# Gating rows inside the experts, with TensorE reading the values at register addresses

## The diff under test

Each token's row in SBUF gets a 129th column, into which GpSimd copies the raw score of the choice at hand before each round of scatters, so the score travels with the row. In the experts, ScalarE takes the sigmoid of that column, and VectorE multiplies by it when it moves the finished rows out of PSUM, which ScalarE did before without a factor. VectorE and ScalarE copy only the keys, two slots each; TensorE loads the four expert numbers of a group into registers itself and reads the values from where they lie. The first layer adds the four rows in pairs with one 256-wide addition per tile, and TensorE adds the two halves while it transposes them. The gather ring has twelve tiles.

```diff
+        token_rows = sb("token_rows", [P, TILES * (D + 1)])
+        xrow = token_rows[:].rearrange("p (t d) -> p t d", d=D + 1)
...
-        Xs0 = [nc.dram_tensor(f"Xs0_{h}", (S0 * P, D), FP32).ap() for h in range(HALVES)]
+        Xs0 = [nc.dram_tensor(f"Xs0_{h}", (S0 * P, D + 1), FP32).ap() for h in range(HALVES)]
...
+                            if k:
+                                pool.wait_ge(sem(f"sorted0_{h}_{q}"), 16 * TBH * k)
+                            mine = slice(h * TH + q * TBH, h * TH + (q + 1) * TBH)
+                            pool.tensor_copy(xrow[:, mine, D], top8_0[:, mine, k]).then_inc(sem("gate_column"), 1)
+                            pool.wait_ge(sem("gate_column"), (h * K0 + k) * 2 + q + 1)
...
-        RING0 = TILES // K0
+        RING0 = 12
...
-            slots_of = {"dve": (0, 3), "act": (3, 4)}
+            slots_of = {"dve": (0, 2), "act": (2, 4)}
...
-                        last = copy(pair_now[:, r % 4, j, :], arena[:, bass.ds(e * (2 * D), 2 * D)])
+                        last = copy(up_now[:, r % 4, j, :], arena[:, bass.ds(e * (2 * D), D)])
...
                 def down(n, r):
+                    if half is not None:
+                        _, chosen = nc.values_load_multi_w_load_instructions(row[0:1, bass.ds(n * G, G)], engines=[mybir.EngineType.PE],
+                                                                             min_val=0, max_val=E0 - 1)
                     pe.wait_ge(s("hidden"), n + 1)
...
-                            last = pe.matmul(dst, hidden[:, r % 2, j * FB + f, :], down_now[:, r % 4, j * FB + f, :],
+                            values = down_now[:, r % 4, j * FB + f, :] if half is None else arena[:, bass.ds(chosen[j] * (2 * D) + D, D)]
+                            last = pe.matmul(dst, hidden[:, r % 2, j * FB + f, :], values,
...
+                    act.activation(gate_now[:, r % 4, :], rows_in[:, r % 4, :, D], ACT.Sigmoid).then_inc(s("gate_now"), 1)
...
+                def scaled_out(n, r, stored_before):
+                    dve.wait_ge(s("down"), n + 1)
+                    dve.wait_ge(s("gate_now"), n + 1)
+                    if stored_before is not None:
+                        dve.wait_ge(s(f"stored{r % 4}"), stored_before)
+                    dve.tensor_tensor(rows_out[:, r % 4, :, :], PS[4 + r % 2][:].rearrange("p (s d) -> p s d", s=BL),
+                                      gate_now[:, r % 4, :].unsqueeze(2).broadcast_to([P, BL, D]), ALU.mult).then_inc(s("rows_out"), 1)
...
-                        last = pe.transpose(PS[7][:, j * P:(j + 1) * P], summed[:, b % 2, j, :], ident)
+                        for i in range(2):
+                            last = pe.matmul(PS[7][:, j * P:(j + 1) * P], pairs[:, b % 2, j, i, :], ident, is_transpose=True, start=(i == 0), stop=(i == 1))
...
-                def gate_rows(b, first):
...
+                def add_pairs(b, first):
+                    if b >= 2 and first == 0:
+                        dve.wait_ge(s("turned"), b - 1)
+                    for j in (first, first + 1):
+                        t = b * TPB + j
+                        dve.wait_ge(sem(f"got0_{t % RING0}"), 16 * K0 * (t // RING0 + 1))
+                        rows4 = four_rows(t)
+                        dve.tensor_tensor(pairs[:, b % 2, j], rows4[:, 0:2], rows4[:, 2:4], ALU.add).then_inc(s("pair"), 1)
```

More of the change, by code:

```diff
@@ L90, in program @@
                    ("stage_done", "stage_go", "plain_in", "cleared0", "cleared1", "cleared2", "zeroed", "experts0_in", "experts2_in",
-                    "toeplitz0", "toeplitz1", "places0_0", "places0_1", "xtok_ready", "rows_stored", *(f"natural{i}" for i in range(5)),
+                    "toeplitz0", "toeplitz1", "places0_0", "places0_1", "xtok_ready", "rows_stored", "gate_column", *(f"natural{i}" for i in range(5)),
                     *(f"x_in{i}" for i in range(B)),
-                    "sorted0_0", "sorted0_1", "sorted2", *(f"got0_{i}" for i in range(8)), *(f"got2_{i}" for i in range(4)))}
+                    *(f"sorted0_{h}_{q}" for h in range(2) for q in range(2)), "sorted2", *(f"got0_{i}" for i in range(12)), *(f"got2_{i}" for i in range(4)))}
         of_stage = [ctx.enter_context(nc.semaphore(f"of_stage_{i}")) for i in range(80)]
@@ L109, in program @@
         xn = sb("xn", [P, N])
-        xtok = sb("xtok", [P, TILES, D])
+        token_rows = sb("token_rows", [P, TILES * (D + 1)])
+        xtok = token_rows[:, 0:TILES * D].rearrange("p (t d) -> p t d", d=D)
+        xrow = token_rows[:].rearrange("p (t d) -> p t d", d=D + 1)
         arena = sb("arena", [P, 16384])
@@ L205, in program @@
         work = sb("work", [P, 8192])
-        zero = arena[:, 15360:16384].rearrange("p (t d) -> p t d", d=D)
+        zero = arena[:, 16384 - 8 * (D + 1):16384]
         centred = work[:, 0:3 * T].rearrange("p (r n) -> p r n", r=3)
@@ L542, in program @@
         top8_0 = sb("top8_0", [P, TILES, 8])
-        gates0 = sb("gates0", [P, TILES, 8])
         idx8_0 = ctx.enter_context(nc.sbuf_tensor("idx8_0", [P, TILES, 8], U32))
@@ L579, in sp_prog @@
                 for b in range(B):
-                    sp.dma_start(xtok[:, tiles_of(b), :], A["L0_attn_x"][b].rearrange("(t p) d -> p t d", p=P)).then_inc(sem(f"x_in{b}"), 16)
+                    sp.dma_start(xrow[:, tiles_of(b), 0:D], A["L0_attn_x"][b].rearrange("(t p) d -> p t d", p=P)).then_inc(sem(f"x_in{b}"), 16)
                 for d, src in plain[0:3]:
@@ L585, in sp_prog @@
                     for i in range(N_CLEAR0):
-                        sp.dma_start(Xs0[h][i * 8 * P:(i + 1) * 8 * P, :].rearrange("(t p) d -> p t d", p=P), zero).then_inc(sem(f"cleared{h}"), 16)
+                        sp.dma_start(Xs0[h][i * 8 * P:(i + 1) * 8 * P, :].rearrange("(t p) d -> p t d", p=P), zero.rearrange("p (t d) -> p t d", d=D + 1)).then_inc(sem(f"cleared{h}"), 16)
                 for d, src in plain[3:]:
@@ L589, in sp_prog @@
                 for i in range(N_CLEAR2):
-                    sp.dma_start(Xs2[i * 4 * P:(i + 1) * 4 * P, :].rearrange("(t p) d -> p t d", p=P), zero[:, 0:4, :]).then_inc(sem("cleared2"), 16)
+                    sp.dma_start(Xs2[i * 4 * P:(i + 1) * 4 * P, :].rearrange("(t p) d -> p t d", p=P), zero[:, 0:4 * D].rearrange("p (t d) -> p t d", d=D)).then_inc(sem("cleared2"), 16)
                 for h in range(HALVES):
@@ L616, in turn_x @@
                     for t in range(TPB):
-                        last = pe.transpose(XT[:, t * P:(t + 1) * P], xtok[:, b * TPB + t, :], ident)
+                        last = pe.transpose(XT[:, t * P:(t + 1) * P], xrow[:, b * TPB + t, 0:D], ident)
                     last.then_inc(s("x_turned"), 1)
@@ L745, in tokens @@
                     act.wait_ge(s("xn_turned"), b + 1)
-                    act.activation(xtok[:, tiles_of(b), :], XN[:].rearrange("p (t d) -> p t d", d=D), ACT.Copy).then_inc(sem("xtok_ready"), 1)
+                    act.activation(xrow[:, tiles_of(b), 0:D], XN[:].rearrange("p (t d) -> p t d", d=D), ACT.Copy).then_inc(sem("xtok_ready"), 1)
                 def copy_scores(b):
@@ L776, in act_prog @@
                     act.activation(positions1[:, q], POS[q][:], ACT.Copy).then_inc(s("positions1"), 1)
-                act.wait_ge(s("top8"), TILES)
-                act.activation(gates0[:], top8_0[:], ACT.Sigmoid)
             def pick(dve, h, k):
@@ L904, in pool_prog @@
                             pool.wait_ge(sem(f"places0_{h}"), 2 * k + q + 1)
-                            for t in range(h * TH + q * TBH, h * TH + (q + 1) * TBH):
+                            if k:
[3 more added lines that the diff above has]
+                            pool.wait_ge(sem("gate_column"), (h * K0 + k) * 2 + q + 1)
+                            for t in range(mine.start, mine.stop):
                                 pool.indirect_dma_start(out=Xs0[h], out_offset=bass.IndirectOffsetOnAxis(ap=place0[k][:, t:t + 1], axis=0),
-                                                        in_=xtok[:, t, :], in_offset=None).then_inc(sem(f"sorted0_{h}"), 16)
+                                                        in_=xrow[:, t, :], in_offset=None).then_inc(sem(f"sorted0_{h}_{q}"), 16)
                 for h in range(HALVES):
-                    pool.wait_ge(sem(f"sorted0_{h}"), 16 * TH * K0)
+                    for q in range(2):
+                        pool.wait_ge(sem(f"sorted0_{h}_{q}"), 16 * TBH * K0)
             return pe_prog, act_prog, dve_prog, pool_prog, sp_prog, pick
@@ L1113, in program, with four_rows @@
         BL = 4
-        got0 = xtok[:].rearrange("p (r k) d -> p r k d", k=K0)
-        RING0 = TILES // K0
+        RING0 = 12
+        more_rows = sb("more_rows", [P, (RING0 - TILES // K0) * K0 * D])
+        def four_rows(t):
+            r = t % RING0
+            buf, r = (token_rows, r) if r < TILES // K0 else (more_rows, r - TILES // K0)
+            return buf[:, r * K0 * D:(r + 1) * K0 * D].rearrange("p (k d) -> p k d", k=K0)
         def fetch_rows(pool, t):
```

(57 more changed lines are left out.)

## The computation

```python
logits = xf @ expert_sel.T
sel = jax.nn.sigmoid(logits)
sel_val, sel_idx = jax.lax.top_k(sel, N_HEADS)          # N_HEADS = 4
gates = zeros(N, n_experts).at[arange(N)[:, None], sel_idx].set(sel_val)
h = jnp.einsum('nd,kde->nke', xf, keys)                 # 64 experts, 128 x 128 keys
scores = jax.nn.relu(h) * gates[:, :, None]
out = jnp.einsum('nke,kev->nv', scores, values)         # 128 x 128 values
```

## The kernel as it stood

| stretch, us | what runs | PE busy | DVE busy | ACT busy | POOL busy | granted PE clock | DMA share |
|---|---|---|---|---|---|---|---|
| 217 to 304 | experts, first half | 76.65 | 41.72 | 49.20 | 0.00 | 0.93 | 0.67 |
| 304 to 389 | experts, second half | 77.02 | 43.66 | 49.59 | 30.53 | 0.95 | 0.77 |
| 400 to 600 | first layer | 150.52 | 139.49 | 106.09 | 94.28 | 0.78 | 0.13 |

### Profiler output for the unedited kernel

One profiled execution on the slowest core, in us unless ns is written; L12 is line 12 of the kernel. 1 busy time (PEld: TensorE's weight loads), 2 busy tenths in 40 slices (PEclk: granted clock), 3 DMA queues, 4 the chain that ended last, 5 costly groups with the idle time before them and its releaser, 6 DMA issues.

```text
span 1197.9 us, 18721 instructions
## 1 busy us (share of the span) xinstructions
PE 941.0 (79%) x5336; PEld 678.5 (57%) x5338; DVE 749.5 (63%) x1934; ACT 443.8 (37%) x857; POOL 486.8 (41%) x547
## 2 busy tenths in 40 slices
PE   6747687699699387788694688999487888888886
PEld 5523333699689155446461455998263787774342
DVE  2974434455355568877445235776466899886887
ACT  4311223466466165565441233333021333323231
POOL 2277777100630477730001700221631999990000
PEclk9858899799899578988796798999577999998998
DMA  9985651476786122210070710111110000000000
GB/s 294 282 225 159 212 172 53 139 220 201 196 238 204 42 51 53 51 29 1 0 211 11 231 41 21 55 55 46 44 29 1 1 1 1 2 1 9 18 18 27
DMA packets 166651, 109.14 MB, mean 91 GB/s; under 512 B 13153, under 2 KB 154817, under 8 KB 166578
## 3 DMA queue, kind: packets, MB, share of 16 engines
q1 hardware_dynamic: 155042, 85.64, 24.9%
q0 software_dynamic: 10592, 21.48, 6.3%
q10 hardware_dynamic: 944, 1.14, 0.3%
HBM read 56.71 MB, written 51.51 MB: 90 GB/s over the span
## 4 chain that ended last, share of the span: by engine, by line
PE 45%; DVE 24%; POOL 11%; DMA 8%; issue 6%; ACT 5%; SPq 1%; DVEq 0%; POOLq 0%; ACTq 0%
PE psum L1244 7%; PE psum L1255 6%; POOL arena L2154 4%; DVE arena L2499 4%; DMA work<-Xs 4%; PE psum L1234 3%; PE psum L947 3%; PE psum L937 3%; PE psum L2406 2%; PE psum L940 2%; POOL arena L2149 2%; POOL arena L2343 2%; DMA arena<-kernel_pad 2%; DVE work L1672 2%; POOL arena L2334 2%
## 5 line engine op out<-in xcount | busy, mean ns | idle before, releaser
L1120 POOL DMA_INDIRECT xtok<-Ys,place x128 | 124.8, 975 | 184.2 <-SPq L1217 89.4
L906 POOL DMA_INDIRECT Xs<-xtok,place x128 | 126.2, 986 | 81.3 <-DVE place L796 43.2
L1180 DVE COPY xn<-arena 128x256 f32 x192 | 46.4, 297 | 79.9 <-issue 79.9
L2406 PE MATMUL psum<-work,xn 128*128 128x512 f32 x128 | 68.3, 670 | 16.4 <-DVEq L2503 16.3
L1284 ACT ACTIVATE work<-psum 128x512 f32<-128x512 f32 (+1 forms) x104 | 49.3, 474 | 84.4 <-PE psum L1255 42.5
L1234 PE MATMUL psum<-cst,work 128*128 128x128 f32 x296 | 55.7, 298 | 22.3 <-DMA work<-Xs 22.0
L2499 DVE SCALAR_TENSOR_TENSOR arena<-psum,arena 128x128 f32<-128x128 f32 x256 | 69.2, 343 | 4.7 <-DVE arena L2499 3.9
L1244 PE MATMUL psum<-work,xn 128*128 128x128 f32 x512 | 70.4, 282 | 1.2 <-ACT xn L1290 1.1
L1255 PE MATMUL psum<-xn,work 128*128 128x128 f32 x512 | 67.6, 275 | 0.0
L1244 PEld LDWEIGHTS psum<-work,xn 128*128 128x128 f32 x512 | 64.3, 197 | 2.3 <-ACT work L1278 1.9
L1278 ACT ACTIVATE work<-psum 128x512 f32<-128x512 f32 (+1 forms) x104 | 49.1, 472 | 36.7 <-PE psum L1234 36.2
(11 more groups left out here) (416 smaller groups left out, 2264.8 us busy)
## 6 DMA issues: line engine op xcount, KB each, us to landing
Xs<-arena SPq DMA_DIRECT2D x32, 512.0 KB, 6.4
work<-Xs SPq DMA_DIRECT2D x64, 256.0 KB, 3.0
Ys<-work SPq DMA_DIRECT2D x64, 256.0 KB, 2.4
arena<-kernel_pad SPq DMA_DIRECT2D x8, 1024.0 KB, 6.8
Xs<-xtok,place POOLq DMA_INDIRECT x160, 2.3
Xs<-arena SPq DMA_DIRECT2D x10, 256.0 KB, 4.6
work<-Xs SPq DMA_DIRECT2D x40, 64.0 KB, 1.8
Ys<-work SPq DMA_DIRECT2D x40, 64.0 KB, 1.5
```

Source lines behind the costliest of these rows:

```text
L906: pool.indirect_dma_start(out=Xs0[h], out_offset=bass.IndirectOffsetOnAxis(ap=place0[k][:, t:t + 1], axis=0), in_=xtok[:, t, :], in_offset ...
L1120: pool.indirect_dma_start(out=got0[:, t % RING0, k, :], out_offset=None, in_=Ys0[t // TH], in_offset=bass.IndirectOffsetOnAxis(ap=place0[k ...
L2406: pe.matmul(PS[4 + n % 4][:], cols(xn, b)[:, t * P:(t + 1) * P], experts[:, 4 * D * i:4 * D * (i + 1)], start=True, stop=True).then_inc(s( ...
```

## Expected

The prediction took TensorE's sequencer, at some 2.5 us a group, to bound the experts and VectorE to set the first layer's step. It summed 1203 + 9 - 17 = 1195 us, range 1178 to 1226.

## Timing with the edit

Change in run time: +1.5%.

The changed kernel took 1223.37 us in the median of four runs (1217.65 to 1227.12), against 1204.53 us before on the same chip. The ratio is 1.0153, with a 95% interval of 1.0095 to 1.021: slower by 1.5%, where 1195 us was forecast. The profiled execution took 1217.65 us; its span is 1215.8 us.

What follows compares the result with a forecast made beforehand.

Steps and rivals of the forecast that it cites:

- Handing out takes about 0.65 us: Experts, TensorE's sequencer: issuing a group's instructions takes about 0.65 us, so some 2.5 us a group against the array's 2.4.
- The load and checks: Experts, TensorE's sequencer: about 1.0 us of load plus 0.75 us of arithmetic and checks, 1.75 to 1.8 us a group.
- 6 to 10: Experts: 64 groups cost 6 to 10 us more, less what waits for rows already hide.
- VectorE as freed of copies: Experts: the change frees VectorE and ScalarE of copying values; no time was given for it.
- cheaper gating shortens the first layer's steps: First layer: four additions replace 4.3 us of gating a batch, 2.2 us shows; 17 to 18 us less in all.
- slack until 217 us: Before the experts: gate copies on GpSimd and the scatter have slack until 217 us.
- strongest way to a slower kernel: Experts: TensorE's queue doesn't hide the loads; 3.1 us a group, 45 us, 1230 us results; slower was given 0.27.
- the forecast sum: Whole kernel: 1203 us, plus 9 us, minus 17 us, gives 1195 us.

## Looking back

### Why the prediction was wrong

**The main cause: TensorE's sequencer became the slowest part of the experts.** The changed kernel has TensorE load four expert numbers a group into registers, check their range and read the values at register addresses. Loading and checking takes its sequencer some 1.45 us a group, and handing out the group's weight loads and matmuls another 1.3 us; the array needs 2.2 to 2.4 us for the same group. With the four range checks left out on TensorE alone the kernel took 1197.68 us instead of 1223.37, so the checks alone cost 25.7 us by the medians (20 us by the profiled executions, all of it in the experts), more than the 18.8 us by which the change is slower. With the numbers loaded twice it took 1309.45 us, and a group grew by 1.44 to 1.50 us, the whole of the second load. Moving the load to the start of the step gained nothing: 1224.57 us.

**The step that failed** was "Handing out takes about 0.65 us, so the sequencer needs some 2.5 us a group, just over the 2.4 of today". The limit was the right one, but its size was not. The 0.65 us came from matmuls at fixed addresses; with values at register addresses handing out took 1.3 us. Of the difference 0.4 us lie in the values' eight pairs, which took 0.67 us instead of 0.27: each slot's values have an address operation of 55 to 60 ns of their own, four of them spread over 0.4 us. The rest is not broken down here. The load and checks were put too high, at 1.75 to 1.8 us against 1.45. So 2.75 us came out instead of 2.5 where nothing else held a group, 0.35 us above the 2.4 of before, and in the mean of a half 2.9 us, 0.5 above: some 33 us for 64 groups instead of 6 to 10. The experts as a whole lost 35.6 us.

Durations of register instructions alone would have misled as well. In one group the load, four checks and four assertions show 0.99 us (0.33, 0.59 and 0.07), but 1.46 us pass from the start of the first to the end of the last. The Trainium skill ("Perfetto Trace Analysis", section "Sequencer-only Instruction (DRAIN, etc)") says that the profile reports only the execution of such an instruction, and neither its fetch and decode nor its waiting; the 0.47 us that no row here shows agree with that.

**A second step was missing from the sum: what VectorE takes on.** The prediction counted VectorE as freed of copies and gave the gating in the experts no price. It scales the finished rows, 692 ns a group, where ScalarE moved them before without a factor in 597 ns. With keys and values copied again and no registers on TensorE the kernel took 1201.87 us, with experts halves of 94.5 and 96.6 us against 87 before; VectorE was full there in some stretches: its work and its register instructions made up 74% of the chain of waits from 268 to 282 us. With TensorE's checks left out the halves took 93.3 and 96.1 us, still 6.4 and 9.0 us more than before. Leaving out VectorE's and ScalarE's checks too took 2 us from each half (90.9 and 94.2 us) and didn't change the ratio (0.9948 against 0.9946), so most of these 6 and 9 us is not their checks. Loads of input rows make up 32% of that kernel's chain of waits over both halves, against 25% before. Whether the loads come later because VectorE's scaling delays the stores ahead of them, or land later because the rows have 516 bytes (3.2 us against 3.0), stays open. A third candidate for the second half was not tried either: with the longer ring GpSimd gathers 48 times there instead of 32.

**What held.** The forecast that cheaper gating shortens the first layer's steps came out: 20.3 us were gained where 17 to 18 were forecast, with steps of 19.6 to 20.0 us instead of 21.9, and four additions of 416 ns a batch, 1.7 us, in place of 4.3 us of gating. The longer scatter didn't keep to the slack until 217 us that the prediction gave it: its last transfers started at 239.7 us, in the first experts half. The half that reads those rows starts at 320.96 us only, so it didn't wait for them; whether they slowed the first half's loads is not separated. The prediction's strongest way to a slower kernel, that TensorE's queue doesn't hide the loads, is what happened, with 2.75 us an undisturbed group instead of the 3.1 named for it. The measured time lies inside the forecast range by that way, not by the one that the forecast sum took.

**Left open.** The layer norm behind the first layer and what follows took 4.6 us more. The granted clock was 0.50 to 0.52 from 612 to 624 us, near the lower of its two levels (1.2 GHz), and 1.00 from 624 us; before, it was 0.70 from 598.5 to 604 us and 1.00 from there. The array had been at 0.50 ahead of both. The same norm took 24.2 us in the kernel before and 28.4 us here. In the other kernels it took 24.2 us (values copied again; numbers loaded twice), 28.4 (stores one group later; TensorE's checks left out) or 30.1 (load at the start of the step; no checks on any engine), so it doesn't follow the time of the experts. Why the clock rose later was not tried.

### What to carry to other kernels

An engine whose array is nearly full has a second budget, its sequencer's: add up register loads, checks, address operations and the handing out of every instruction for one round, by elapsed time and with register addresses counted, and compare that sum with the array's time. Work that is moved out of copies and into addresses is paid there, and moving it to another place in the round won nothing here. Where the code that makes a loaded number already keeps it in range, its check is the first cost to weigh.

### What the runs showed of the hardware that was not expected

A register load of four numbers on TensorE took 331 ns, where VectorE took 757 ns for three, so prices of register work don't carry over from engine to engine; the check of each number, 146 ns, cost more than its share of the load. Nor is the price of a load fixed: moved to the start of the group's step, it took 330 to 668 ns.

Rows of 516 bytes landed in DRAM much later than rows of 512. The DMA issues of the changed kernel (KB each, us from issue to landing):

```profile
Xs<-arena SPq DMA_DIRECT2D x32, 516.0 KB, 14.7
...
Xs<-token_rows,place POOLq DMA_INDIRECT x160, 4.6
```

Before, the clears landed in 6.4 us and the scatters in 2.3, with as many packets (166651 against 166654). The experts began no later for it, at 215.4 us against 217.3. The loads of such rows landed in 3.2 us instead of 3.0. Rows of another length were not tried, so that the four bytes alone do it is not shown.
